# A four-layer graph network stack: the loop over batch elements replaced by straight-line code

### What is the reference?

```python
x = _layernorm(x + L0(x, adj, Wq, Wk, Wv))      # linear attention, masked, rows normalised
x = _layernorm(x + L1(x, adj, weight, bias))    # graph convolution
x = _layernorm(x + L2(x, adj, adj, ...))        # gated graph unit, three steps
x = _layernorm(x + L3(x, adj, Wq, ..., bo))     # masked softmax attention, 8 heads
```

### Which lines change?

`passes` no longer runs a loop on the engine. It calls `body` eighteen times in Python with constant element numbers, so each engine's code is written out in full, and the semaphore targets and DMA addresses that were computed from a register become constants. The order of the instructions in a pass and the buffers stay as they were. The five calls drop the engine argument.

```diff
-        def passes(eng, body):
-            body(0, None, None)
-            body(1, 0, None)
-            with eng.Fori(0, B - 2) as it:
-                body(it + 2, it + 1, it)
-            body(None, B - 1, B - 2)
-            body(None, None, B - 1)
+        def passes(body):
+            for k in range(B + 2):
+                body(*[b if 0 <= b < B else None for b in (k, k - 1, k - 2)])
...
-            passes(pe, body)
+            passes(body)
```

More of the change, by code:

```diff
@@ L251, in body @@
                     sp.dma_start(XIN, xv[(i + 1) % B]).then_inc(x_in, 16)
-            passes(sp, body)
+            passes(body)
             sp.wait_ge(x_in, 16 * (B + 1))
@@ L361, in body @@
                     xT_lo(i + 1)
-            passes(gp, body)
+            passes(body)
         @block.scalar
@@ L546, in body @@
                         prob_copy(t, B_, 1)
-            passes(act, body)
+            passes(body)
         @block.vector
@@ L841, in body @@
                     assert b is None or count[which] == per, (which, count[which])
-            passes(dve, body)
+            passes(body)
         @block.tensor
```

### What does the profiler show before the change?

The page is one execution under the profiler, slowest core; times in us unless marked ns, Lnnn a source line. Parts: engine busy times, 40 slices in busy tenths (PEclk is TensorE's granted clock), DMA queues, the critical chain, the costliest instruction groups (busy, mean ns, idle before and its releaser), DMA issues.

```text
span 2485.0 us, 37970 instructions
## 1 busy us (share of the span) xinstructions
PE 2164.2 (87%) x12214; PEld 1708.5 (69%) x12214; DVE 1528.4 (62%) x3423; ACT 1267.3 (51%) x2500; POOL 1009.4 (41%) x1154
## 2 busy tenths in 40 slices
PE   5889989898889989888898889989888898889965
PEld 4667676776767767676777767767676776767743
DVE  5556576665657656575665756656575665756632
ACT  3335555464554636555464554636455464555644
POOL 3024444344343434444344443534444344443533
PEclk8999999899999999999999999999999999999977
DMA  3011020111202121030111202021020111202030
GB/s 114 1 48 37 18 69 25 37 43 36 60 19 47 31 53 43 19 69 27 35 43 37 58 19 58 20 52 43 19 68 27 35 43 40 55 19 60 18 78 16
DMA packets 65657, 101.77 MB, mean 41 GB/s; under 512 B 11424, under 2 KB 31136, under 8 KB 65440
## 3 DMA queue, kind: packets, MB, share of 16 engines
q1 hardware_dynamic: 65440, 98.87, 15.7%
HBM read 23.34 MB, written 8.39 MB: 13 GB/s over the span
## 4 chain that ended last, share of the span: by engine, by line
issue 42%; PE 29%; POOL 19%; DVE 5%; ACT 3%; POOLq 1%; DMA 0%; SPq 0%; DVEq 0%; ACTq 0%
POOL fa L308 8%; PE ps L850 7%; POOL rsum L302 6%; PE ps L851 6%; PE ps L852 6%; PE ps L872 4%; PE ps L952 2%; POOL fa L354 2%; PE ps L966 1%; POOL rstd L297 1%; ACT fa L401 1%; ACT pT L396 1%; POOL ra L272 1%; DVE stats L627 1%; DVE xn L772 1%
## 5 line engine op out<-in xcount | busy, mean ns | idle before, releaser
L302 POOL TENSOR_TENSOR rsum<-esum,mhalf 128x2 f32<-128x2 f32 x256 | 195.3, 763 | 971.0 <-ACT fa L401 971.0
L672 DVE CUSTOM_DVE_ANT_0 fa<-ps,mask 128x512 f32<-128x512 f32 x512 | 332.2, 686 | 263.0 <-PE ps L938 260.5
L952 PE MATMUL ps<-ident,fa 128*128 128x128 f32 x2048 | 342.7, 293 | 170.1 <-POOL fa L308 102.0
L308 POOL TENSOR_SCALAR fa<-fa,rsum 128x512 f32<-128x512 f32 x512 | 442.8, 877 | 52.7 <-POOL rsum L302 52.7
L952 PEld LDWEIGHTS ps<-ident,fa 128*128 128x128 f32 x2048 | 253.0, 149 | 286.9 <-issue 91.5
L396 ACT COPY pT<-ps 128x512 f32<-128x512 f32 x512 | 298.9, 584 | 267.0 <-PE ps L952 265.8
L401 ACT ACTIVATE fa<-fa,nmax 128x512 f32<-128x512 f32 x512 | 366.3, 723 | 38.8 <-DVE nmax L672 38.8
L659 DVE TENSOR_TENSOR ra<-ps,ra 128x512 fp32r<-128x512 f32 x224 | 152.4, 689 | 347.2 <-ACT ra L494 181.5
L872 PE MATMUL ps<-adjT,ra 128*128 128x512 f32 x1024 | 269.8, 419 | 20.5 <-DVE ra L782 13.1
L872 PEld LDWEIGHTS ps<-adjT,ra 128*128 128x128 f32 x1024 | 204.4, 202 | 74.3 <-DVE ra L782 18.5
L938 PE MATMUL ps<-ra 128*128 128x512 f32 x512 | 188.8, 451 | 2.2 <-ACT vf L467 1.2
(11 more groups left out here) (183 smaller groups left out, 4738.9 us busy)
## 6 DMA issues: line engine op xcount, KB each, us to landing
ra<-ra SPq DMA_DIRECT2D x512, 128.0 KB, 2.4
fa<-in_x_T SPq DMA_DIRECT2D x17, 512.0 KB, 5.7
fa<-in_x SPq DMA_DIRECT2D x17, 512.0 KB, 5.2
out<-fa SPq DMA_DIRECT2D x16, 512.0 KB, 4.1
fa<-in_L_gnn_w_w SPq DMA_DIRECT2D x3, 512.0 KB, 8.2
adj_n<-in_adj SPq DMA_DIRECT2D x1, 1024.0 KB, 5.5
fa<-in_L_gnn_u_w SPq DMA_DIRECT2D x2, 256.0 KB, 9.2
fa<-in_L_gnn_Wk SPq DMA_DIRECT2D x1, 256.0 KB, 5.7
```

Of the source, the lines that this page charges most:

```text
L302: nc.gpsimd.tensor_tensor(rsum[:, 2 * k:2 * k + 2], esum[:, 2 * k:2 * k + 2], mhalf[:, 4:6], ALU.pow).then_inc(rs_r, 1)
L308: nc.gpsimd.tensor_scalar(SC[:, g], SC[:, g], rsum[:, 2 * k + u:2 * k + u + 1], 1.0, ALU.mult, ALU.mult).then_inc(nrm, 1)
L672: nc.vector.tensor_tensor_reduce(out=SC[:, s % RING], in0=ps[:, 4 + u], in1=mask[:, 2 * (k % 8 // 4) + u], scale=-1.0, scalar=3.0e38, op0= ...
L952: ins = nc.tensor.transpose(dst[:, a, u * P:(u + 1) * P], SC[:, (2 * k + u) % RING, kt * P:(kt + 1) * P], ident[:, :])
```

### What were the times without the change?

| | |
|---|---|
| time, median of 3 runs (lowest to highest) | 2481.36 us (2473.95 to 2492.97) |
| profiled execution: its own time | 2486.78 us |
| profiled execution: span | 2485.0 us |
| mean granted TensorE clock | 0.936 |
| TensorE matmul, share of the span | 87% |
| VectorE / ScalarE / GpSimd | 62% / 51% / 41% |
| instructions in the profile | 37970 |
| instruction fetch (two queues) | 2.23 MB + 0.66 MB |
| one pass of 147 us (879 to 1026 us): TensorE busy | 132.66 us |

### Did it help?

The edit saved 2.5% of the run time.

The kernel after took 2418.78 us (median of 4 runs, 2417.53 to 2420.49), the kernel before 2479.98 us beside it (median of 4, 2473.95 to 2492.97). The ratio is 0.9747, with a 95% interval of 0.9707 to 0.9786: about 61 us, or 2.5%, faster. The profiled execution of the kernel after took 2420.49 us, with a span of 2418.7 us, 66.3 us less than the span of before.

A forecast was written before the change was run, and what follows sets the result against it. TensorE was taken to bound the steady state, busy about 132 of a pass's 147 us. The sum was 2481 - 46 (stops at the seams) - 3 (registers and clock together) = 2432 us, range 2400 to 2458.

The forecast's parts named there:

- TensorE's stop at the seam leads; VectorE's does not: Between two loop passes, TensorE's stop leads the restart, despite VectorE's 2.34 us stop; nearly all 46 us on the path.
- 13 stops of 3.5 us, 46 us: Before TensorE's first matmul of a pass, 13 jumps back cost 3.5 us each; writing out takes 46 us off.
- The loop's register arithmetic, 0 to 10 us: Register arithmetic for the waits goes too; hardly any TensorE idle time is explained by it, so 0 to 10 us.
- No more code to fetch: Code grows fourteenfold, but 2.89 MB was already fetched, the loop's anew every pass; straight code needs no more.
- The clock: Shortly after the seam, clock fell to 0.57 for some 4 us; up to 20 us in all may come back.
- The way to the other side: Denser TensorE gets half clock some 11 us more per pass, costing 5.5 against 3.5 us: 2507 us; slower by over 1%: 0.03.

### Why was the prediction right, and where its sum was short?

The main cause: at each seam between two passes the loop's closing branch on TensorE took 3.5 to 4.9 us, 13 times, because the loop's code was fetched anew, and TensorE, which sets the pace there, stood still for 45.9 us in all. Written out, the kernel has no such branch. It took 2418.8 us instead of 2480.0 us, ratio 0.9747. That the fetch is the cause is shown by the loop itself: kept on all engines, and only placed so that its code was not fetched again, it had branches of 0.2 us and took 2412.2 us.

- **TensorE's stop at the seam leads; VectorE's does not.** The prediction took nearly the whole stop of TensorE off the time, and held VectorE's stop of 2.3 us to be covered. Right, and shown: with TensorE alone written out the kernel took 2419.8 us, though VectorE still stopped 13 times for 30.9 us; with all engines but TensorE written out it took 2492.6 us, no gain.
- **13 stops of 3.5 us, 46 us.** Right. TensorE's idle time fell by 46.1 us between the two profiles. With six jumps left instead of 13 the kernel took 2446.9 us, 41 of the 69 us that writing it out gained beside it.
- **The loop's register arithmetic, 0 to 10 us.** It is worth nothing measurable: written out but with registers for the element numbers it took 2413.0 us.
- **No more code to fetch.** Right, and more than that: 102 packets of TensorE's code against 136. The prediction read from 76 bytes an instruction that the loop's code was fetched in every pass, but did not ask why. Where the loop began was enough to decide it: with TensorE's loop at the first instruction of a 16 KB piece of code it took 2412.2 us with all loops in place, and at instruction 208 of such a piece 2480.7 us. So it was not the loop that was dear, but a loop body that did not stay on the engine and was fetched again, nine pieces in each trip.
- **The clock is the mis-sized term.** The sum was 49 us; the medians gave 61 and the profiled pair 66. The prediction said up to 20 us might come back from half clock (1.2 of 2.4 GHz) some 8 us behind the seam, and put 3 us in the sum, for this and the registers together. Measured, TensorE's busy time for the same matmuls fell by 20.2 us, and its half-clock time from 322 to 295 us. Not all of the 20.2 us need be clock: 27 us at half clock, for an engine that is always busy, would give 14. The sign came out as forecast, but mostly from other places: the fall of the clock that the prediction read stayed and gave 9.8 us from 1.5 to 12.6 us into the pass, while 12.7 us came right behind the seam, where half clock went from 2.14 to 0 us a pass, 6.3 us came at 81 to 99 us, and 9.8 us were given back at 44 to 61 us. Two stops without a jump, set in the written-out kernel at the same seams, show how little the size follows the length of the stop: stops that lengthen the seam by 2.8 us gave 2466.8 us, and by 3.5 us 2512.8 us. In the second, the passes behind the seams lost 44 us, with more half clock, where behind the loop's stops they lost 19.
- **The way to the other side, a denser TensorE given half clock for longer.** On the whole it did not come: TensorE's busy share rose from 87% to 89% and the mean granted clock from 0.936 to 0.939. At one place there was more of it: at 44 to 61 us of a pass half clock rose from 7.35 to 9.71 us, where the 9.8 us were given back; whether the denser work did that is not shown. The traces of kernels with 13 stops at the seams, by jump or by additions, had 302 to 398 us at half clock, those without or with hidden ones 251 to 295 us.

Still open: which stops pull the clock down and which do not. A stop longer by 0.7 us at 13 places changed the time by 46 us, far more than its own 9 us, and no run here settles why. Nor does one show how the prefetch hint keeps the code of a loop that, as far as its edit tells, lay where it was fetched again without the hint.

### What carries over to other kernels?

When the engine that sets the pace stops at the head of each trip of a loop with no producer to wait for, look at its closing branch and at the fetches of its code: several microseconds with a fetch beside them meant here that the body's code had not stayed on the engine. Writing the loop out is one cure; a prefetch hint (2416.8 us), another place for the loop's first instruction (2412.2 us) or a seam moved to where the engine waits anyway (2418.2 us) gave about as much here and keep the code small. A stop is dearer than its length where the clock falls behind it, and that part is measured, not computed.

### What did the runs show of the hardware that was not expected?

- A loop of some 1666 TensorE instructions (1602 recorded in a trip, and 64 that four branches skip, counted from the kernel) can run without any fetch of code: none in 1880 us with the hint, none in 1876 us with the loop at the head of a piece. The Trainium skill, page Runtime: NRT & Kernel Launch, section Instruction fetch mechanics, says that the prefetch is purely sequential and that a taken branch to code outside the current window of 2 pages waits for a fetch. The dear branches, with a fetch in each, agree with the wait. The 2 pages do not agree: a branch back over 6 to 7 pieces took 0.21 us, so TensorE kept that many here.
- In these runs it was all or nothing. A body begun at instruction 208 was fetched whole in every trip, nine pieces each (137 packets over the run), one begun at instruction 0 not again after its first trip (19 packets over the run).
- Register arithmetic on all engines, over 3000 instructions in a run, ran beside the work at no cost that shows: 2413.0 us with it, 2418.8 us without.
- In the written-out kernel every pass from the fourth on took 142.7 to 143.5 us, and with the longer artificial stop 150.1 to 150.3 us, while in the kernel before they ranged from 146.8 to 151.1 us. In both of the even ones the half-clock stretches stand at nearly the same place of almost every pass: 13.7 us a pass in the first, 20.5 us in the second. In the kernel with TensorE's loop at instruction 0 they do not repeat from pass to pass: 6.8 to 17.1 us, with passes of 141.3 to 145.2 us. Its 2412.2 us, less than the written-out kernel's, go with less half clock, 265 against 295 us in the run.
